# Float32r products with W in two parts, a ring of 24 tiles, and register loops, in a batched x·W with row sums

## The chip, the cores and the metric

One core of one Trainium2 chip. The metric is the time of one execution on the device, in microseconds (us), as the median of several runs.

## What is computed

```python
entities = jnp.einsum('be,le->bl', entity_idxs, W)     # x: 1024 x 12500 of 0.0 and 1.0, W: 128 x 12500
s = jnp.sum(entity_idxs, axis=1)
s_safe = jnp.where(s != 0, s, 1.0)
scale = jnp.where(s != 0, 1.0 / s_safe, 1.0)
return entities * scale[:, None]                       # y: 1024 x 128, all float32
```

## The kernel before, in words

The host lays out x transposed, so that the contraction (12500 entities) lies on the partitions: one tile is 128 entities, with 1024 columns of x and 128 columns of W beside them, 1152 float32 words per partition (`ROW`), 0.590 MB. There are 97 full tiles and one short one of 84 rows. TensorE takes 128 columns of x as the stationary operand and the tile's W as the moving one; the eight groups of 128 rows of the result are the eight banks of `acc`, and every tile adds to all eight. So a tile is eight products, `multiply` (L495), and there are 784 in all.

x holds 0 and 1, which are exact in bfloat16, so the top halves of its words are used in place, with no copy (`top`, L114). W is split into three bf16 parts (`PARTS`), and one column of ones gives the row sums, 385 columns. ScalarE makes the first and the second part (`top_part` L293, `mid_part` L296) and VectorE the remainders: `rest_of` (L369) writes W minus its top half to `w_rest`, `lo_part` (L372) the third part. The split runs one unit of three tiles ahead of the products: the W beside a unit's x belongs to the next unit.

Since x might hold words that aren't exact in bf16, each unit's low halves are summed (`low_sum`, L305 on ScalarE and L383 on VectorE): VectorE takes three quarters of the columns (`DVE_WORDS`), ScalarE one. At the end the sums are reduced to `any_low`, a product of one column spreads it, `inexact` is set, and all engines read it: if it is not zero, a second, full float32 computation follows. With these data it does not.

SP issues all loads. 90 tiles come in 35 pieces (`PIECES`) of 4, 3, 2 and 1 tiles into a ring of 18 tiles, `xw`; a piece may be issued when the unit that it overwrites has been multiplied and checked by both engines (L236 to L238). GpSimd waits for each piece and raises one semaphore per ring slot (L218 to L220). A head tile with the W of the first unit, `xw_head`, comes before the ring; the last six tiles come bank by bank, `x_final`, with three of their W tiles, `w_alone`, apart. Loading the last tiles by bank lets bank 0 finish first: `finish` (L448) on VectorE reads the row sum, adds the three parts out of PSUM (`add_parts` L443), and inverts; GpSimd, ScalarE and at last VectorE (L467) scale, and SP stores `y` in five transfers.

The orders are written out by hand: on each engine one loop over rounds of six units (`Fori`, L330, L414, L513), with the last round of ScalarE and VectorE unrolled, then the ends. The wait ahead of a unit's products and that ahead of the ring's reuse are

```python
wait_split(unit_split(SLOTS * i + s))
for j in range(UNIT):
    pe.wait_ge(slot_in[UNIT * s + j], i + 1)
    mm = multiply(top(unit_x(s))[:, j, :], parts[:, s, j, :])
```

Of the kernel before, what the change touches and what calls it, by code (L numbers as in the profile page):

```python
# [6 lines left out]
F32 = mybir.dt.float32  # L7
BF16 = mybir.dt.bfloat16
# [7 lines left out]
LOW, TOP = 0, 1  # L16
PARTS = 3
# [4 lines left out]
UNIT = 3  # L22
SLOTS = 6
RING = SLOTS * UNIT
ROUNDS = 5
UNITS = ROUNDS * SLOTS
LOOP = UNITS * UNIT
PIECES = (3, 3, 4, 4, 4,
          4, 4, 4, 3, 3,
          4, 4, 4, 3, 3,  # L30
          3, 3, 3, 3, 2, 2, 2,
          2, 2, 2, 2, 2, 1, 1, 1, 1, 1, 1, 1, 1)

LAST = 6
FINAL = tuple((b, 0, LAST) for b in range(7)) + ((7, 0, 4), (7, 4, LAST))

CHECKED = ((0, 2), (2, 4), (4, 6), (6, 7), (7, 8), (8, 9))
# [3 lines left out]
POOL_PAIRS = 2  # L41

ALONE = LAST - UNIT


def edges(short, B, L):

    shapes = [(P, B + (1 + UNIT) * L), (short, B + L), (P, ALONE * L)]
    shapes += [(P, (j1 - j0) * P) for _, j0, j1 in FINAL]
    at, table = 0, []  # L50
    for rows, cols in shapes:
        table.append((at, rows, cols))
        at += rows * cols
    return table


def rec_kernel(nc, loop, ends, out, E):
# [3 lines left out]
    short = E - (1 + LOOP + LAST) * P  # L61
    table = edges(short, B, L)
    ONES = PARTS * L
    N = ONES + 1
    NF, NC = len(FINAL), len(CHECKED)
    CHECKS = 2 + UNITS + NC

    DVE_WORDS = 3 * B // 4
    FIRST_TILE = [sum(PIECES[:k]) for k in range(len(PIECES))]
    assert 0 < short <= P and N < 512 and sum(PIECES) == LOOP and SLOTS % 2 == 0  # L70
# [11 lines left out]
    with ExitStack() as ctx:  # L82
# [7 lines left out]
        xw_head = sb("xw_head", [P, B + (1 + UNIT) * L], F32)  # L90
        xw_short = sb("xw_short", [P, ROW], F32)
        w_alone = sb("w_alone", [P, ALONE * L], F32)
        x_final = sb("x_final", [P, BANKS, LAST, P], F32)
        w_rest = sb("w_rest", [P, 4, UNIT * L], F32)
        parts_head = sb("parts_head", [P, 1, N], BF16)
        parts_short = sb("parts_short", [P, 1, N], BF16)
        parts = sb("parts", [P, SLOTS, UNIT, N], BF16)
        parts_alone = sb("parts_alone", [P, ALONE, N], BF16)
        low_max = sb("low_max", [P, 2 * CHECKS], F32)
        dve_out = sb("dve_out", [P, 2, UNIT * DVE_WORDS // 2], BF16)  # L100
        act_out = sb("act_out", [P, 2, 2 * LAST * P], BF16)
# [8 lines left out]
        def half(words, dt, h):  # L110

            return words.bitcast(dt).rearrange("p j (f h) -> p j f h", h=2)[:, :, :, h]

        def top(words):  # L114
            return half(words, BF16, TOP)

        def low(words):
            return half(words, U16, LOW)
# [4 lines left out]
        def unit_x(s, c0=0, c1=B):  # L123

            return xw[:, s * UNIT:(s + 1) * UNIT, c0:c1]

        def unit_w(s):
            return xw[:, s * UNIT:(s + 1) * UNIT, B:ROW]

        WHOLE = 1 + LOOP + LAST
# [4 lines left out]
        head_in = sem("head_in")  # L137
        short_in = sem("short_in")
        piece_in = [sem(f"piece_in_{k}") for k in range(len(PIECES))]
        slot_in = [sem(f"slot_in_{j}") for j in range(RING)]  # L140
        final_in = [sem(f"final_in_{k}") for k in range(NF)]
        ones_set = sem("ones_set")
        rest_done = sem("rest_done")
        top_parts_done = sem("top_parts_done")
        lo_done = sem("lo_done")
        alone_in = sem("alone_in")
        alone_rest_done = sem("alone_rest_done")
        alone_top_parts_done = sem("alone_top_parts_done")
        alone_lo_done = sem("alone_lo_done")
# [25 lines left out]


        SHORT_SPLIT, HEAD_SPLIT, UNIT_0_SPLIT = 1, 2, 3

        def unit_split(u):
            return u + 3  # L180


        SHORT_REST, HEAD_REST, UNIT_0_REST, ALONE_REST = 3, 2, 0, 3

        w_head = xw_head[:, B:ROW]
        w_unit_0 = xw_head[:, ROW:ROW + UNIT * L]

        def used(u):

            return u + 7  # L190


        out_pairs = out.rearrange("(p b) l -> p b l", b=BANKS)
# [7 lines left out]

        DVE_CHECKS = 3

        def dve_share(c):

            return last_words(c).shape[1] // (2 if c + 1 < DVE_CHECKS else 4) if c < DVE_CHECKS else 0

        @block.gpsimd
        def _(pool):
            nc.gpsimd.memset(parts_head[:, :, ONES:N], 1.0)  # L210
            nc.gpsimd.memset(parts_short[:, :, ONES:N], 1.0)
            nc.gpsimd.memset(parts[:, :, :, ONES:N], 1.0)
            nc.gpsimd.memset(parts_alone[:, :, ONES:N], 1.0)
# [15 lines left out]
        def _(sp):  # L229
            sp.dma_start(xw_short[0:short, :], edge(1)).then_inc(short_in, 16)  # L230
            sp.dma_start(xw_head[:, :], edge(0)).then_inc(head_in, 16)  # L231
# [8 lines left out]
            sp.dma_start(w_alone[:, :], edge(2)).then_inc(alone_in, 16)  # L240
# [51 lines left out]
        def _(act):  # L292
# [41 lines left out]
            for s in range(SLOTS):  # L334
                unit_parts(ROUNDS - 1, s)
                if s + 1 < SLOTS:
                    unit_check(ROUNDS - 1, s)
# [263 lines left out]
```

## Time and profile before

| | |
|---|---|
| median of 3 runs | 147.78 us (147.65 to 148.23) |
| the profiled execution: its own time | 147.63 us |
| the profiled execution: its span, first to last instruction | 145.8 us |
| TensorE products busy | 133.4 us, 785 of them |
| TensorE weight loads busy | 76.6 us |
| VectorE busy | 82.8 us, 159 instructions |
| ScalarE busy | 66.9 us, 148 instructions |
| moved by DMA | 58.18 MB, mean 399 GB/s |

A time of one execution stands 1.83 us above its span. Products are pipelined: a single one is recorded at 328 ns, while the distance from one to the next is shorter; only that distance tells what a product costs in a stream. The share of busy time is an average over the span.

### The profile page before, as it was taken

To read this page: it belongs to the slowest core of one execution; us is meant where nothing else is said; L and a number is where in the kernel's file an instruction comes from. 1 tells how busy PE (TensorE), PEld (TensorE's weight loads), DVE (VectorE), ACT (ScalarE), POOL (GpSimd) and SP (SyncE) were. 2 spreads that over 40 slices of the span, in tenths; PEclk is the share of its full clock that TensorE was granted. 3 is DMA by queue.
4 is the path that set the end of the run, shared out by engine and by line. 5 is a ranking of instruction groups with operands and counts; after the bars stand their busy time and mean duration, and the time that the engine had idled before them with its cause. 6 is when DMAs were issued, how large, how long until landed. Compare 5 with 4: busy or idle time off the path is not lost.

```text
span 145.8 us, 2417 instructions
## 1 busy us (share of the span) xinstructions
PE 133.4 (91%) x785; PEld 76.6 (53%) x785; DVE 82.8 (57%) x159; ACT 66.9 (46%) x148; POOL 2.9 (2%) x14
## 2 busy tenths in 40 slices
PE   0599969599999999989999999999999999999990
PEld 0245635355555555545656655565556655565550
DVE  0445642529716596462479655566381837566894
ACT  3444540508504565252267533445461715456682
POOL 1000000000000000000000000000000000000060
PEclk9999999999999999999999999999999999999999
DMA  4999999999999999999999999999999999999913
GB/s 145 420 425 460 410 415 454 415 415 440 437 410 436 426 425 427 450 415 425 418 428 425 428 423 425 432 422 422 420 427 414 432 403 417 410 404 401 385 65 108
DMA packets 7447, 58.18 MB, mean 399 GB/s; under 512 B 830, under 2 KB 1726, under 8 KB 3986
## 3 DMA queue, kind: packets, MB, share of 16 engines
q1 hardware_dynamic: 7442, 58.13, 95.8%
q14 instruction: 4, 0.03, 0.1%
q8 instruction: 1, 0.02, 0.0%
HBM read 57.60 MB, written 0.52 MB: 399 GB/s over the span
## 4 chain that ended last, share of the span: by engine, by line
PE 53%; DMA 42%; SPq 2%; DVE 1%; issue 1%; POOLq 0%
PE acc L493 53%; DMA xw<-loop 42%; SPq L239 1%; DVE y_sum L444 0%; SPq L230 0%; SPq L231 0%; DVE any_low L472 0%; DVE row_sum L438 0%; PE acc L539 0%; DVE inexact L474 0%; DVE row_sum L441 0%; POOLq L220 0%; DVE y L467 0%
## 5 line engine op out<-in xcount | busy, mean ns | idle before, releaser
L493 PE MATMUL acc<-parts,xw 128*128 128x385 bf16 x720 | 120.0, 328 | 3.9 <-POOLq L220 3.5
L493 PEld LDWEIGHTS acc<-parts,xw 128*128 128x128 bf16 x720 | 69.6, 98 | 54.4 <-POOLq L220 6.1
L370 DVE TENSOR_TENSOR w_rest<-xw 128x384 f32<-128x384 f32 x30 | 16.7, 558 | 51.9 <-POOLq L220 51.9
L294 ACT ACTIVATE parts<-xw 128x384 bf16<-128x384 bf16 x30 | 15.7, 525 | 65.0 <-POOLq L220 63.0
L385 DVE SCALAR_TENSOR_TENSOR dve_out<-xw 128x1152 bf16<-128x1152 uint16 x30 | 40.6, 1352 | 0.0
L307 ACT ACTIVATE act_out<-xw 128x768 bf16<-128x768 uint16 x30 | 24.8, 827 | 0.0
L374 DVE TENSOR_TENSOR parts<-w_rest 128x384 bf16<-128x384 f32 x31 | 17.4, 561 | 2.9
L298 ACT ACTIVATE parts<-w_rest 128x384 bf16<-128x384 bf16 x31 | 16.3, 527 | 4.9 <-DVE w_rest L370 3.1
L493 PE MATMUL acc<-parts_short,xw_short 84*128 84x385 bf16 x8 | 2.7, 522 | 5.3 <-ACT parts_short L298 5.3
L307 ACT ACTIVATION_READ_ACCUMULATOR act_out<-xw (+1 forms) x30 | 5.6, 186 | 0.0
L307 ACT ACTIVATE act_out<-x_final 128x768 bf16<-128x768 uint16 (+3 forms) x6 | 4.7, 779 | 1.5 <-issue 1.5
L493 PE MATMUL acc<-parts,x_final 128*128 128x385 bf16 x24 | 5.2, 326 | 0.0
L225 POOL TENSOR_SCALAR y<-y_sum,row_sum 128x128 f32<-128x128 f32 x4 | 2.4, 604 | 138.3 <-DVE row_sum L441 138.3
L493 PE MATMUL acc<-parts_alone,x_final 128*128 128x385 bf16 x24 | 5.1, 326 | 0.0
L493 PEld LDWEIGHTS acc<-parts_short,xw_short 84*128 84x128 bf16 x8 | 1.0, 140 | 6.2 <-issue 6.2
L444 DVE TENSOR_REDUCE y_sum<-acc 128x256 f32<-128x768 f32 (+1 forms) x5 | 3.9, 787 | 0.0
L493 PEld LDWEIGHTS acc<-parts_alone,x_final 128*128 128x128 bf16 x24 | 2.3, 97 | 1.9 <-ACT parts_alone L298 0.4
L493 PEld LDWEIGHTS acc<-parts,x_final 128*128 128x128 bf16 x24 | 2.3, 98 | 1.6
L493 PE MATMUL acc<-parts_head,xw_head 128*128 128x385 bf16 x8 | 2.8, 528 | 0.0
L370 DVE TENSOR_TENSOR w_rest<-xw_short 84x128 f32<-84x128 f32 x1 | 0.3, 288 | 4.4 <-DMA xw_short<-ends 4.4
L385 DVE DVE_READ_ACCUMULATOR dve_out<-xw (+1 forms) x30 | 2.5, 84 | 0.0
L385 DVE SCALAR_TENSOR_TENSOR dve_out<-x_final 128x384 bf16<-128x384 uint16 (+1 forms) x3 | 1.6, 536 | 0.6 <-issue 0.6
(42 smaller groups left out, 17.0 us busy)
## 6 DMA issues: line engine op xcount, KB each, us to landing
xw<-loop SPq DMA_DIRECT2D x9, 2304.0 KB, 19.1
xw<-loop SPq DMA_DIRECT2D x10, 1728.0 KB, 19.2
xw<-loop SPq DMA_DIRECT2D x8, 1152.0 KB, 18.4
xw<-loop SPq DMA_DIRECT2D x8, 576.0 KB, 19.2
x_final<-ends SPq DMA_DIRECT2D x7, 384.0 KB, 14.6
xw_head<-ends SPq DMA_DIRECT2D x1, 768.0 KB, 4.9
out<-y SPq DMA_DIRECT2D x3, 128.0 KB, 1.7
xw_short<-ends SPq DMA_DIRECT2D x1, 378.0 KB
```

The costliest lines, as they stand in the source:

```text
L225: nc.gpsimd.tensor_scalar(y[:, b, :], y_sum[:, b, :], row_sum[:, b, 1:2], None, ALU.mult).then_inc(y_pool_ready, 1)
L239: sp.dma_start(xw[:, j:j + n, :], piece(k)).then_inc(piece_in[k], 16)
L294: nc.scalar.activation(parts[0:rows, :, 0:L], top(words), ACT.Copy)
L298: return nc.scalar.activation(parts[0:rows, :, L:2 * L], rest, ACT.Copy)
L307: return nc.scalar.activation(tiles(act_out[0:rows, buf, 0:n * f], n), low(words), ACT.Copy, accum_out=low_max[0:rows, bass.ds(CHECKS + co ...
L370: return nc.vector.tensor_tensor(tiles(w_rest[0:rows, buf, 0:n * L], n), words, top(words), ALU.subtract)
L374: return nc.vector.tensor_tensor(parts[0:rows, :, 2 * L:3 * L], words, top(words), ALU.subtract)
L385: return nc.vector.scalar_tensor_tensor(tiles(dve_out[0:rows, buf, 0:n * f // 2], n), low(words[:, :, 0:f // 2]), 0.0, low(words[:, :, f / ...
L444: return nc.vector.tensor_reduce(y_sum[:, b0:b1, :], acc[:, b0:b1, 0:ONES].rearrange("p b (k l) -> p b l k", k=PARTS), AX.X, ALU.add)
L493: return nc.tensor.matmul(acc[:, b, 0:N], x, parts, start=first, stop=last)
```

## The change

- Every product is in float32r (a 4-byte type of TensorE). W has two parts, made by VectorE alone: a copy of W to float32r (`high`), and W minus that (`split`). With two columns of ones the moving operand has 258 columns in place of 385.
- x must be written as float32r before TensorE may read it: ScalarE copies it from `xw` to `x_ring`, a ring of 4 tiles (two units of two tiles), and that is all it does until the end. The last tiles' x goes to `x_last` in nine copies.
- VectorE checks all the low halves in the loop, and six of the eight banks at the end; ScalarE checks two banks. Two of VectorE's checks stand behind `y`.
- The ring has 24 tiles. The first 72 tiles come in pieces of 6, twenty more in 5, 4, 3, 2, 2, 1, 1, 1, 1; the last five by bank. There is no head tile; the W of a tile is beside its x, and `w_last` holds the W of the last five.
- A ring slot is free when VectorE has checked it and ScalarE has copied it; products don't matter. GpSimd raises one semaphore, `tiles_in`, by the number of tiles of a piece.
- The loops go over units by registers: ring slots are addressed by a register (`bass.ds`), and in the last 20 tiles `unit_singly` waits, copies and splits tile by tile.

```diff
-LOW, TOP = 0, 1
-PARTS = 3
-UNIT = 3
-SLOTS = 6
-RING = SLOTS * UNIT
...
-LAST = 6
+LOW = 0
+SUM = 2
+UNIT = 2
+SLOTS = 2
+DEEP = SLOTS * UNIT
+RING = 24
+PIECE = 6
+MAIN = 3 * RING
+TAIL = (5, 4, 3, 2, 2, 1, 1, 1, 1)
+PIECES = (PIECE,) * (MAIN // PIECE) + TAIL
+LAST = 5
...
-POOL_PAIRS = 2
+POOL_PAIRS = 3
+DVE_CHECKS = 6
...
-    ONES = PARTS * L
-    N = ONES + 1
+    N = SUM + 2 * L
...
+        x_ring = sb("x_ring", [P, DEEP, B], F32R)
+        parts = sb("parts", [P, DEEP, N], F32R)
+        x_last = sb("x_last", [P, BANKS, LAST, P], F32R)
+        parts_last = sb("parts_last", [P, LAST, N], F32R)
...
             for k, n in enumerate(PIECES):
                 pool.wait_ge(piece_in[k], 16)
-                for j in range(n):
-                    pool.sem_inc(slot_in[FIRST_TILE[k] % RING + j], 1)
+                pool.sem_inc(tiles_in, n)
...
-                last_unit = (FIRST_TILE[k] + n - 1) // UNIT
-                if last_unit >= SLOTS:
-                    sp.wait_ge(products_done, used(last_unit - SLOTS))
-                    sp.wait_ge(dve_checked, used(last_unit - SLOTS))
-                    sp.wait_ge(act_checked, used(last_unit - SLOTS))
+                last_tile = FIRST_TILE[k] + n - 1
+                if last_tile >= RING:
+                    sp.wait_ge(dve_checked, used((last_tile - RING) // UNIT))
+                    sp.wait_ge(x_ready, in_ring(last_tile - RING))
...
         @block.scalar
...
+            def unit(base, i, s):
+                u = base // UNIT + SLOTS * i + s
+                act.wait_ge(tiles_in, UNIT * u + UNIT)
+                act.wait_ge(products_done, used(u - SLOTS))
+                at = DEEP * i + slot(s)
+                nc.scalar.activation(x_ring[:, slot(s):slot(s) + UNIT, :], xw[:, bass.ds(at, UNIT), 0:B],
+                                     ACT.Copy).then_inc(x_ready, UNIT)
...
+            with act.Fori(0, MAIN // RING) as r:
+                with act.Fori(0, RING // DEEP) as i:
+                    for s in range(SLOTS):
+                        unit(RING * r, i, s)
...
+            for k, (b, j0, j1) in enumerate(FINAL):
+                act.wait_ge(final_in[k], 16)
+                nc.scalar.activation(x_last[:, b, j0:j1, :], x_final[:, b, j0:j1, :],
+                                     ACT.Copy).then_inc(x_last_ready, 1)
...
+            check(6)
             scale(3)
+            check(7)
         @block.vector
...
+            def split(words, parts, count, rows=P):
+                nc.vector.tensor_copy(parts[0:rows, :, SUM:SUM + L], words).then_inc(high_done, 1)
+                dve.wait_ge(high_done, count)
+                return nc.vector.tensor_tensor(parts[0:rows, :, SUM + L:N], words,
+                                               parts[0:rows, :, SUM:SUM + L].bitcast(F32), ALU.subtract)
...
+            def unit(base, i, s):
+                u = base // UNIT + SLOTS * i + s
+                dve.wait_ge(tiles_in, UNIT * u + UNIT)
+                dve.wait_ge(products_done, used(u - SLOTS))
+                at = DEEP * i + slot(s)
+                split(xw[:, bass.ds(at, UNIT), B:ROW], parts[:, slot(s):slot(s) + UNIT, :],
+                      u + 2).then_inc(parts_ready, UNIT)
+                check_unit(u, i, s)
...
             check(0)
             check(1)
+            check(2)
             finish(0)
-            check(2)
+            check(3)
             finish(1)
...
                                     ALU.mult).then_inc(y_last_ready, 1)
+            check(4)
+            check(5)
...
+            with pe.Fori(0, LOOP // DEEP) as i:
                 for s in range(SLOTS):
-                    wait_split(unit_split(SLOTS * i + s))
                     for j in range(UNIT):
-                        pe.wait_ge(slot_in[UNIT * s + j], i + 1)
-                        mm = multiply(top(unit_x(s))[:, j, :], parts[:, s, j, :])
+                        t = DEEP * i + slot(s) + j
+                        pe.wait_ge(parts_ready, in_ring(t))
+                        pe.wait_ge(x_ready, in_ring(t))
+                        mm = multiply(x_ring[:, slot(s) + j, :], parts[:, slot(s) + j, :])
                     mm.then_inc(products_done, 1)
```

On TensorE, the head of the program and one unit of the loop stood as follows before (a row is an instruction with its output, its inputs, its columns and what it waits for; x8 says how many alike follow one another):

```order
L493 MATMUL acc<-parts_head,xw_head 128x385 [waits lo_done,top_parts_done,head_in]
L493 MATMUL acc<-parts_head,xw_head 128x385 x7
L513 UNCONDITIONAL_BRANCH
L513 ISA
L517 REGISTER_ALU [waits lo_done,top_parts_done]
L493 MATMUL acc<-parts,xw 128x385 [waits slot_in_0]
L493 MATMUL acc<-parts,xw 128x385 x7
L493 MATMUL acc<-parts,xw 128x385 [waits slot_in_1]
```

and in the changed program, from the first products to the third tile of the loop:

```order
L432 MATMUL acc<-parts,x_ring 128x258 [waits parts_ready,x_ready]
L432 MATMUL acc<-parts,x_ring 128x258 x7
L444 UNCONDITIONAL_BRANCH
L444 ISA
L432 MATMUL acc<-parts,x_ring 128x258 [waits x_ready,parts_ready]
L432 MATMUL acc<-parts,x_ring 128x258 x7
L448 REGISTER_ALU
L432 MATMUL acc<-parts,x_ring 128x258 [waits x_ready,parts_ready]
L432 MATMUL acc<-parts,x_ring 128x258 x7
```

The stationary operand is now read from the copy `x_ring`, and each tile waits for ScalarE's copy and VectorE's split instead of for the landing; the loop holds four tiles, not eighteen.

On VectorE, one unit of the loop before (the first row is the remainder, the second the third part, the last the check):

```order
L370 TENSOR_TENSOR w_rest<-xw 128x384 [waits top_parts_done]
L380 REGISTER_ALU [waits products_done]
L374 TENSOR_TENSOR parts<-w_rest 128x3x128 [waits rest_done]
L411 REGISTER_ALU
L385 ISA [waits dve_checked]
L385 SCALAR_TENSOR_TENSOR dve_out,low_max<-xw 128x1152
```

and one unit of the changed loop:

```order
L339 REGISTER_ALU [waits tiles_in]
L314 ISA [waits products_done]
L314 COPY parts<-xw 128x2x128
L315 REGISTER_ALU
L316 TENSOR_TENSOR parts<-xw,parts 128x2x128 [waits high_done]
L321 ISA [waits dve_checked]
L321 ISA
L321 SCALAR_TENSOR_TENSOR dve_out,low_max<-xw 128x1024
```

The split now stands ahead of the check of the same two tiles, and the copy into `parts` waits for the products two units back, where before only the third part did, five units back.

## Rows read from the trace of the kernel before

**Rows 1.** The page, part 1: busy us, share of the span and instructions.

```profile
PE 133.4 (91%) x785; PEld 76.6 (53%) x785; DVE 82.8 (57%) x159; ACT 66.9 (46%) x148; POOL 2.9 (2%) x14
```

**Rows 2.** The page, part 3: the input queue, and what HBM gave.

```profile
q1 hardware_dynamic: 7442, 58.13, 95.8%
...
HBM read 57.60 MB, written 0.52 MB: 399 GB/s over the span
```

**Rows 3.** Stretches (us): length, busy per engine (instructions), clock, DMA share, GB/s.

```profile
0.00:8.00 8.00, 2.75 (x9) 1.34 (x10) 2.39 (x7) 3.70 (x9) 0.53 (x10) 1.00 0.78 290
...
40.00:60.00 20.00, 19.85 (x121) 11.45 (x120) 12.44 (x22) 9.38 (x22) 0.00 (x0) 1.00 1.00 427
...
120.00:130.00 10.00, 10.00 (x63) 5.97 (x61) 6.63 (x11) 5.63 (x12) 0.00 (x0) 1.00 1.02 412
```

**Rows 4.** Short stretches around the end of the stream, same columns.

```profile
136.00:137.00 1.00, 1.00 (x8) 0.60 (x7) 0.61 (x3) 0.48 (x3) 0.00 (x0) 1.00 1.04 402
...
138.00:138.50 0.50, 0.50 (x5) 0.30 (x4) 0.50 (x2) 0.00 (x0) 0.00 (x0) 1.00 0.92 330
...
139.00:139.50 0.50, 0.50 (x5) 0.30 (x4) 0.50 (x5) 0.50 (x1) 0.50 (x2) 1.00 0.18 64
```

**Rows 5.** The transfers of x_final: issues (last starts at 129.4), and the last one's landing.

```profile
L242 SPq DMA_DIRECT2D x_final<-ends x9: 365/1185/3201, 118.5 to 129.4; - x9
...
x_final<-ends SPq DMA_DIRECT2D x1, 128.0 KB, 11.2
```

**Rows 6.** The chain that ended last: start us, us, what.

```profile
73.77 61.02 PE acc L493 x371
...
134.81 7.59 PE acc L493 x45
```

**Rows 7.** Groups by shape: busy us, mean ns, then idle before.

```profile
L493 PEld LDWEIGHTS acc<-parts,xw 128*128 128x128 bf16 x720 | 69.6, 98 | 54.4 <-POOLq L220 6.1 <-issue 2.4 <-ACT parts L298 0.5
L385 DVE SCALAR_TENSOR_TENSOR dve_out<-xw 128x1152 bf16<-128x1152 uint16 x30 | 40.6, 1352 | 0.0
L307 ACT ACTIVATE act_out<-xw 128x768 bf16<-128x768 uint16 x30 | 24.8, 827 | 0.0
...
L370 DVE TENSOR_TENSOR w_rest<-xw 128x384 f32<-128x384 f32 x30 | 16.7, 558 | 51.9 <-POOLq L220 51.9
...
L444 DVE TENSOR_REDUCE y_sum<-acc 128x256 f32<-128x768 f32 x3 | 2.8, 946 | 0.0
...
L307 ACT ACTIVATE act_out<-x_final 128x1152 bf16<-128x1152 uint16 x1 | 1.2, 1164 | 1.0 <-issue 1.0
...
L385 DVE SCALAR_TENSOR_TENSOR dve_out<-xw_head 128x384 bf16<-128x384 uint16 x1 | 0.6, 550 | 0.0
```

**Rows 8.** VectorE in order of time, one unit: start us, us, what.

```profile
51.36 0.56 DVE L370 TENSOR_TENSOR w_rest<-xw 128x384 f32<-128x384 f32 x1
52.02 0.56 DVE L374 TENSOR_TENSOR parts<-w_rest 128x384 bf16<-128x384 f32 x1
52.50 1.35 DVE L385 SCALAR_TENSOR_TENSOR dve_out<-xw 128x1152 bf16<-128x1152 uint16 x1
53.78 0.08 DVE L385 DVE_READ_ACCUMULATOR dve_out<-xw  x1
53.78 0.55 DVE L370 TENSOR_TENSOR w_rest<-xw 128x384 f32<-128x384 f32 x1
```

**Rows 9.** DMA between 24 and 26.5 us: the instruction queue (packets, MB, share).

```profile
q8 instruction: 1, 0.02, 2.7%
```

**Rows 10.** In order of time, the last instructions of VectorE.

```profile
143.42 0.23 DVE L472 TENSOR_REDUCE any_low<-low_max 128x1 bf16<-128x76 f32 x1
...
143.91 0.14 DVE L474 TENSOR_SCALAR inexact<-acc 1x1 int32<-1x1 f32 x1 [0.26 <-PE acc L539]
```

**Rows 11.** In order of time, early weight loads; in brackets the idle time before.

```profile
5.53 0.15 PEld L493 LDWEIGHTS acc<-parts_short,xw_short 84*128 84x128 bf16 x1 [0.17 <-issue]
5.85 0.15 PEld L493 LDWEIGHTS acc<-parts_short,xw_short 84*128 84x128 bf16 x1 [0.17 <-issue]
```

More of the change, by code:

```diff
@@ L7 @@
 F32 = mybir.dt.float32
+F32R = mybir.dt.float32r
 BF16 = mybir.dt.bfloat16
@@ L292, in _ @@
         def _(act):
-            def top_part(words, parts, rows=P):
-                nc.scalar.activation(parts[0:rows, :, 0:L], top(words), ACT.Copy)
-            def mid_part(parts, n, buf, rows=P):
-                rest = top(tiles(w_rest[0:rows, buf, 0:n * L], n))
-                return nc.scalar.activation(parts[0:rows, :, L:2 * L], rest, ACT.Copy)
-            def split(words, parts, n, buf, count, rows=P):
-                top_part(words, parts, rows)
-                act.wait_ge(rest_done, count)
-                mid_part(parts, n, buf, rows).then_inc(top_parts_done, 1)
@@ L314, in _ @@
-            split(tiles(w_unit_0, UNIT), parts[:, 0, :, :], UNIT, UNIT_0_REST, UNIT_0_SPLIT)
-            act.wait_ge(ones_set, 1)
-            low_sum(tiles(xw_short[0:short, DVE_WORDS:B], 1), 1, 1, rows=short).then_inc(act_checked, 5)
-            low_sum(tiles(xw_head[:, DVE_WORDS:B], 1), 0, 0).then_inc(act_checked, 1)
-            def unit_parts(i, s):
-                u = SLOTS * i + s
-                act.wait_ge(slot_in[UNIT * s + UNIT - 1], i + 1)
-                act.wait_ge(products_done, used(u + 1 - SLOTS))
-                split(unit_w(s), parts[:, (s + 1) % SLOTS, :, :], UNIT, (s + 1) % 2, unit_split(u + 1))
@@ L325, in unit_check @@
-            def unit_check(i, s):
-                u = SLOTS * i + s
-                act.wait_ge(act_checked, used(u - 2))
-                low_sum(unit_x(s, DVE_WORDS), u + 2, (s + 1) % 2).then_inc(act_checked, 1)
-            with act.Fori(0, ROUNDS - 1) as i:
-                for s in range(SLOTS):
-                    unit_parts(i, s)
-                    unit_check(i, s)
[L334 to L337, printed above, removed]
@@ L428, in check @@
+            with dve.Fori(0, MAIN // RING) as r:
+                with dve.Fori(0, RING // DEEP) as i:
+                    for s in range(SLOTS):
+                        unit(RING * r, i, s)
+            dve.wait_ge(w_last_in, 16)
+            split(w_last[:, :, :], parts_last[:, :, :], MAIN // UNIT + 2).then_inc(parts_last_ready, 1)
+            with dve.Fori(0, sum(TAIL) // DEEP) as i:
+                for s in range(SLOTS):
+                    unit_singly(MAIN, i, s)
             def check(c):
@@ L512, in _ @@
-            multiply(top(tiles(xw_head[:, 0:B], 1))[:, 0, :], parts_head[:, 0, :]).then_inc(products_done, 1)
-            with pe.Fori(0, ROUNDS) as i:
+            pe.wait_ge(x_ready, 1)
+            pe.wait_ge(parts_ready, 1)
+            multiply(x_ring[0:short, SHORT_SLOT, :], parts[0:short, SHORT_SLOT, :],
+                     first=True).then_inc(products_done, 2)
+            with pe.Fori(0, LOOP // DEEP) as i:
                 for s in range(SLOTS):
-                    wait_split(unit_split(SLOTS * i + s))
@@ L524, in _ @@
             for k, (b, j0, j1) in enumerate(FINAL):
-                pe.wait_ge(final_in[k], 16)
-                order = [*range(ALONE, LAST), *range(ALONE)] if k == 0 else [*range(j0, j1)]
-                for n, j in enumerate(order):
-                    if k == 0 and j == ALONE:
-                        wait_split(unit_split(UNITS))
-                    if k == 0 and j == 0:
-                        pe.wait_ge(alone_top_parts_done, 1)
-                        pe.wait_ge(alone_lo_done, 1)
-                    x = half(x_final[:, b, j:j + 1, :], BF16, TOP)[:, 0, :]
-                    mm = product(b, x, last_parts(j), last=j1 == LAST and n == len(order) - 1)
+                pe.wait_ge(x_last_ready, k + 1)
@@ L535, in _ @@
+                for j in range(j0, j1):
+                    mm = product(b, x_last[:, b, j, :], parts_last[:, j, :], last=j == LAST - 1)
                 if j1 == LAST and any(b + 1 == end for _, end in PAIRS):
```

250 lines of the change are left out of this document (86 added, 164 removed).

## The prediction

> **What bounds the kernel now.** I read the engine shares first: TensorE is busy for 91% of the span, VectorE for 57%, ScalarE for 46% [rows 1]. The DMA rows stand beside them: the input queue fills 95.8% of sixteen engines, and HBM gives 57.60 MB [rows 2]. So two resources are nearly full, and the shares alone do not say which one sets the end. By stretches, the stream runs at 427 GB/s in mid-span, 412 where pieces are one or two tiles, about 402 in the final x, and after 138 us it thins from 330 to 64 GB/s while TensorE stays full [rows 3, 4]. The last x transfer is issued at 129.4 us and takes 11.2 to land, so at 140.6 us [rows 5]. The chain of waits then gives the order: from 73.8 us it is one run of 371 products in 61.02 us, and after a short wait 45 products to 142.4 us [rows 6]. **The stream paces the first half; from 74 us on TensorE is the end, 1.8 us behind the last data.** One product with its weight load costs 61.02 / 371 = 0.164 us, 385 columns; the loads (98 ns each) lie beside the products [rows 6, 7]. A tile of x and W is 0.590 MB, 1.38 us of stream at 427 GB/s, against 8 x 0.164 = 1.32 us of TensorE: almost a tie.
>
> **TensorE, removed and added.** 784 products of 385 bf16 columns become 784 of 258 float32r columns (8 on the short tile, 736 in the loop, 40 at the end). No row of this kernel shows a float32r product. Low bound: columns as now, load hidden, 258 / 385 x 0.164 = 0.110 us. High bound from rows: the load in front of each product, 0.098 + 0.110 = 0.208 us. The stream allows 1.38 / 8 = 0.172 us. I take 0.110, since the nearest rows, the loads of now, lie wholly beside products, and a float32r product is still longer than they are. TensorE then works 0.9 us per tile and waits for data. The words of a float32r load are twice as wide, and that is what could break this. The Trainium skill (TensorE: Matmul & The Clock Gate, Weight-path perf modes) says that fast weight load is on only for types other than FP32, and under LDWEIGHTS gives columns / 1.2, so 107 ns: an estimate by that page is 0.11 us with the load hidden and 0.217 in series, which speaks against the change only in series.
>
> **ScalarE.** It loses two W parts and a share of the check per unit, and gains one copy of 2048 elements per two tiles. From 827 ns for 768 elements and 1164 for 1152 [rows 7] the slope is 0.88 ns, so 1.95 us per unit of two tiles, where the stream takes 2.76. Hidden. The ring for TensorE has two units: a copy waits for the products two units back, but 1.95 + 16 x 0.110 is under 2 x 2.76, so it closes no loop. If TensorE fell to the high bound it would hide the copies altogether.
>
> **VectorE.** Per unit of two tiles: a copy and a subtraction of 256 elements and a check of 1024. An operation of 384 elements takes 558 ns, the check 1352 ns for 1152 elements and 550 for 384 [rows 7], so about 0.42, 0.42 and 1.22 us. In the steady run a dependent operation starts 0.66 us after a 0.56 us one (0.10 for the semaphore), the next independent one 0.08 early, and the unit repeats after 2.42 us with register steps in between that cost nothing [rows 8]. So 0.42 + 0.10 + 0.34 + 1.14 = **2.0 us per unit against 2.76**; hidden. In the tail, with tiles split singly, 2 x 0.6 + 1.14 = 2.3 per unit, against 2.8. The split of w_last (640 elements) puts 1.7 us between them, which ten tail units repay. The copy may go faster than a subtraction, so 0.42 is its upper bound, and below it nothing is won while the stream leads.
>
> **Stream.** SP no longer waits for products, only for the check and the copy. A piece of 6 tiles takes 8.3 us to arrive and 3 x 2.0 to be used; with four pieces in the ring three are always under way. No starvation, so the stream keeps its pace: 2.32 MB by 8 us (290 GB/s [rows 3]); the 42.86 MB to the end of the twelfth piece at 427, so 102.9 us; 12.1 MB of tail and w_last at about 420, so 131.8 us; 2.62 MB of final x at 402, so **138.3 us**. That is where the stream thins now [rows 4], so the stream gives nothing back; larger pieces and smaller cancel within 0.3 us. The first six tiles land at about 11.7 us, later than the first tiles now, which costs nothing while TensorE has slack of a third.
>
> **The late packet.** In the last 2 us the stream is thin: 64 GB/s is what two or three of sixteen engines give at full pace, so some are behind the others (140.6 against 138.5). One instruction packet of 16 KB on queue 8 stands between 24 and 26.5 us [rows 9], and I read it as the code of TensorE, which had then run 104 products with their loads, 208 instructions, and holds more in its queue. From there the lateness could stay with its engine to the end. The changed loop holds 32 products in place of 144, and up to its last product the program of TensorE is 80 pairs of load and product, some 175 instructions; the next block would be asked for at the end or not at all. The Trainium skill (Runtime: NRT & Kernel Launch, Instruction fetch mechanics) has blocks of 16 KiB, 256 instructions, fetched in sequence over a DMA queue; the row agrees in size. I take the lateness as gone; its price, 2.0 us, is a rival.
>
> **The end, on VectorE.** The last tile of the loop lands at 131.8. From there VectorE does in series: its split 0.6, the check 1.14, checks 0 to 2 (320 elements) 3 x 0.52, finish of bank pairs 3 x 1.05, one more check 0.55, two single banks 2 x 0.65, y 0.3: 8.6 us, so 140.4. The reduction of a pair over 3 parts, 768 elements, takes 946 ns [rows 7]; over 2 parts I take 0.70, and 0.42 for a single bank. ScalarE's last copy and bank 7's products are done by about 139.3, so VectorE leads. Then checks 4 and 5, placed behind y, 1.1: 141.5. Now the row from any_low to inexact takes 0.63 (143.42 to 144.05), and the span ends 1.78 later [rows 10]: 143.9. Some dozen handovers of 0.05 us, as the rows between show, add 0.6: 144.5. The profiled run took 147.63 for a span of 145.8, so 1.8 around it: 146.3; with the rounding of these sums **146.2 us**. The median of before is 147.78, 0.15 over the profiled one, so the forecast is 1.1% faster.
>
> **Rivals.** (1) **The lateness stays** (another fetch, or a cause that isn't code): all landings 1.6 to 2.0 later, 147.9 us, no change. For: all transfers from 25 us on seem to carry it. (2) **Weight load in series, or of wide words**: the slower side. TensorE starts at 11.7 with 776 products; at 0.208 us they end at 173.1, VectorE and the rest need 4.5, around it 1.8: 179 us. It decides above 0.172 us a product; at 0.172 itself the time is 11.7 + 133.5 + 6.3 = 151.5. For: the load has no row. Against: loads of now take 98 ns and hide. (3) **Four passes** for each product: 776 x 0.44 = 341, so 359 us. [...] (4) **The clock**: the early loads are 0.32 us apart, half speed, though the recorded clock is 1.00 [rows 11]. TensorE was then idle before; after the change it rests a third of the time. At that level a product is 0.215 us, over the stream's 0.172, so in mid-span it would fill up and recover; falling at the end, banks take 1.08 us against 0.82 of landing, 2.1 us in all: 148.3 or a little more.
>
> **How the numbers follow.** Forecast 0.57, lateness 0.18, weight load 0.16, four passes 0.03, clock 0.06. The forecast's own spread is 145.2 to 147.5: VectorE's copy at half its price and no handovers below, tail units of 2.6 us above. The range goes to 151.0, products just under the break-even, and leaves out the rest of (2) and (3). A change under 0.5% (0.74 us, 147.04 to 148.52) cannot be told from none. Faster: nine tenths of the forecast, 0.50; same: the rest of it and most of (1), 0.25; slower: (2), (3), most of (4) and a little of (1), 0.25.
>
> **What would show it.** Right: product spacing 0.11 us with loads beside; TensorE idle a third, waiting on ScalarE or VectorE copies; x_final landing near 138.5 with no thin end; VectorE leading the chain from 132 us. Wrong: TensorE at 99% and its products leading the chain from the first piece on (2, 3); a thin end and the same landing of 140.6 (1); spacings of 0.215 in the last 10 us (4). VectorE units above 2.76 us would refute the hidden split.

## The result, and the profile after

The changed kernel takes **146.76 us** (median of 20 runs, 146.50 to 147.34) against 147.72 for the one before in the same sessions (20 runs): a ratio of 0.9942, with an interval of 0.9934 to 0.9951. That is 0.6% faster, clear of noise, inside the range and 0.6 us above the forecast of 146.2. The profiled span is 144.5 us against 145.8. Of these 1.3 us the time of the same executions keeps 1.1 (147.63 - 146.51): 2.0 us stand around the span now, 1.8 before. The profiled execution is one of the fastest; the median is 0.25 above it.

The page of the changed kernel, parts 1 and 3 (busy us, share and instructions; then DMA queues by packets, MB and share):

```profile
PE 106.5 (74%) x785; PEld 99.7 (69%) x785; DVE 97.0 (67%) x243; ACT 97.3 (67%) x72; POOL 4.1 (3%) x14
...
q1 hardware_dynamic: 5282, 58.13, 95.5%
q14 instruction: 1, 0.01, 0.0%
HBM read 57.60 MB, written 0.52 MB: 402 GB/s over the span
```

TensorE fell from 91% to 74% [rows 1], VectorE and ScalarE rose to 67%, and the input queue is as full as before [rows 2]. The q8 instruction packet [rows 9] is no longer in the span.

The chain that ended last (start us, us, what):

```profile
43.97 26.15 DMA xw<-loop
...
76.81 26.15 DMA xw<-loop
...
105.61 26.58 DMA xw<-loop
...
133.57 5.29 PE acc L432 x38
138.88 0.35 DVE row_sum L374 x2
...
141.19 0.92 DVE dve_out L321 x4
142.19 0.22 DVE any_low L411
```

Where the chain before had 371 products in a row [rows 6], it now runs through the transfers to 132.2 us; TensorE holds only its last 5.3 us.

The groups by shape (busy us, mean ns, idle before and what ended it):

```profile
L432 PE MATMUL acc<-parts,x_ring 128*128 128x258 f32 x736 | 98.8, 291 | 28.1 <-ACT x_ring L265 27.0 <-ACT x_ring L274 0.7 <-DVE parts L316 0.2
L432 PEld LDWEIGHTS acc<-parts,x_ring 128*128 128x128 f32 x736 | 92.8, 194 | 34.1 <-issue 32.0 <-DVE parts L316 1.7
L265 ACT ACTIVATE x_ring<-xw 128x2048 fp32r x36 | 67.8, 1911 | 36.0 <-POOLq L186 26.1 <-PE acc L432 9.9
```

and in order of time TensorE and VectorE in mid-span:

```profile
56.01 4.09 PE L432 MATMUL acc<-parts,x_ring 128*128 128x258 f32 x32 [1.71 <-ACT x_ring L265]
...
53.92 0.29 DVE L314 CAST parts<-xw 128x256 fp32r x1 [1.81 <-POOLq L186]
54.32 0.42 DVE L316 TENSOR_TENSOR parts<-xw,parts 128x256 fp32r<-128x256 f32 x1
54.66 1.22 DVE L321 SCALAR_TENSOR_TENSOR dve_out<-xw 128x1024 bf16 x1
55.81 0.08 DVE L321 DVE_READ_ACCUMULATOR dve_out<-xw  x1
55.81 0.29 DVE L314 CAST parts<-xw 128x256 fp32r x1
```

To get a product's distance, take the last product's own duration off the run and divide by the number less one: (4.09 - 0.29) / 31 = **0.123 us**, against 0.164 [rows 6]. A load lasts 0.194 us, twice a load of before, and longer than the distance, so two are under way at a time. VectorE's unit repeats after 55.81 - 53.92 = 1.89 us, ScalarE's copy takes 1.91; the stream brings a unit in 2.74.

The end of the stream. Short stretches (length, busy per engine, clock, DMA share, GB/s), the issues of x_final (last start 128.1) and the last one's landing:

```profile
137.00:138.00 1.00, 1.00 (x8) 0.68 (x6) 1.00 (x6) 0.84 (x2) 0.83 (x2) 1.00 0.51 169
138.00:138.50 0.50, 0.50 (x5) 0.50 (x5) 0.38 (x2) 0.50 (x1) 0.50 (x2) 1.00 0.04 12
...
L207 SPq DMA_DIRECT2D x_final<-ends x9: 1057/2793/4582, 106.0 to 128.1; - x9
...
x_final<-ends SPq DMA_DIRECT2D x1, 64.0 KB, 10.7
```

The last x has landed at 138.8 us, where it was 140.6 [rows 5]. The trace records when each of the sixteen DMA engines delivers its part of a transfer. For the last transfer of x, and for how far its slowest engine is behind the median engine (the ninth of the sixteen to deliver):

```
                 median engine   slowest engine   behind by
before           139.0           140.6            1.6
changed          138.0           138.8            0.8
```

So in this trace, of 1.8 us, **1.0 is a faster stream** and **0.8 less lateness** of one engine. The first holds up better than the second. In eight other traces with the same pieces (among them a second one of this kernel, changed_again) the median engine delivers the last x at 138.0 to 138.2 us in six, at 138.5 in changed_again, and at 141.1 in one_part, where the stream waits for TensorE; but the slowest engine is 0.7 to 1.6 us behind in them, 1.1 in changed_again. From the last landing to the end of the span it took 5.2 us before and 5.7 now: the net is 1.3 us of span.

### The profile page after: what moved, and what is told of

It is laid out like the page before. It is cut to its first block, busy times and chain, and to the rows that moved or that the text cites. A ratio compares the mean times of both kernels' runs of the same rounds, so it can differ in the third digit from the quotient of the medians.

```text
span 144.5 us, 2881 instructions
## 1 busy us (share of the span) xinstructions
PE 106.5 (74%) x785; PEld 99.7 (69%) x785; DVE 97.0 (67%) x243; ACT 97.3 (67%) x72; POOL 4.1 (3%) x14
## 4 chain that ended last, share of the span: by engine, by line
DMA 79%; PE 7%; ACT 5%; DVE 3%; issue 2%; SPq 1%; DVEq 1%; ACTq 0%; POOLq 0%
DMA xw<-loop 79%; PE acc L432 7%; ACT x_ring L265 4%; SPq L203 1%; DVE dve_out L321 1%; DVE y_sum L380 1%; ACT x_ring L274 1%; DVEq L356 0%; DVE parts L314 0%; DVE row_sum L374 0%; SPq L196 0%; DVEq L355 0%; DVE parts L316 0%; DVE any_low L411 0%; DVE row_sum L377 0%
## 5 line engine op out<-in xcount | busy, mean ns | idle before, releaser
L432 PE MATMUL acc<-parts,x_ring 128*128 128x258 f32 (+1 forms) x744 | 100.9, 292 | 33.9 <-ACT x_ring L265 27.0
L432 PEld LDWEIGHTS acc<-parts,x_ring 128*128 128x128 f32 (+1 forms) x744 | 94.6, 195 | 39.9 <-issue 32.0
L265 ACT ACTIVATE x_ring<-xw 128x2048 fp32r x36 | 67.8, 1911 | 36.0 <-POOLq L186 26.1
L321 DVE SCALAR_TENSOR_TENSOR dve_out<-xw 128x1024 bf16 x46 | 56.1, 1220 | 0.0
L314 DVE CAST parts<-xw 128x256 fp32r (+1 forms) x56 | 15.1, 269 | 34.8 <-POOLq L186 25.6
L316 DVE TENSOR_TENSOR parts<-xw,parts 128x256 fp32r<-128x256 f32 (+1 forms) x56 | 21.2, 379 | 4.7 <-DVE parts L314 0.3
L274 ACT ACTIVATE x_ring<-xw 128x1024 fp32r x20 | 19.6, 1049 | 4.3 <-POOLq L186 4.3
L287 ACT ACTIVATE x_last<-x_final 128x640 fp32r<-128x640 f32 (+2 forms) x9 | 5.8, 674 | 0.3
L432 PE MATMUL acc<-parts_last,x_last 128*128 128x258 f32 x40 | 5.6, 290 | 0.0
L432 PEld LDWEIGHTS acc<-parts_last,x_last 128*128 128x128 f32 x40 | 5.0, 189 | 0.5 <-ACT x_last L287 0.5
## 6 DMA issues: line engine op xcount, KB each, us to landing
xw<-loop SPq DMA_DIRECT2D x4, 576.0 KB, 26.5
```

Of the source, the lines that this page charges most:

```text
L265: nc.scalar.activation(x_ring[:, slot(s):slot(s) + UNIT, :], xw[:, bass.ds(at, UNIT), 0:B], ACT.Copy).then_inc(x_ready, UNIT)
L274: nc.scalar.activation(x_ring[:, slot(s) + j:slot(s) + j + 1, :], xw[:, bass.ds(at, 1), 0:B], ACT.Copy).then_inc(x_ready, 1)
L287: nc.scalar.activation(x_last[:, b, j0:j1, :], x_final[:, b, j0:j1, :], ACT.Copy).then_inc(x_last_ready, 1)
L314: nc.vector.tensor_copy(parts[0:rows, :, SUM:SUM + L], words).then_inc(high_done, 1)
L316: return nc.vector.tensor_tensor(parts[0:rows, :, SUM + L:N], words, parts[0:rows, :, SUM:SUM + L].bitcast(F32), ALU.subtract)
L321: return nc.vector.scalar_tensor_tensor(tiles(dve_out[0:rows, buf, 0:n * f // 2], n), low(words[:, :, 0:f // 2]), 0.0, low(words[:, :, f / ...
```

## The experiments

All ratios are to the kernel before; the changed kernel's is 0.9942 (0.9934 to 0.9951).

**small_pieces.** Is the stream faster because of its larger transfers?

```diff
-PIECE = 6
+PIECE = 3
```

> The changed kernel with the first 72 tiles in pieces of 3 in place of 6; nothing else. Theory (each transfer has a fixed cost of its own in the stream): twelve more transfers cost 12 x 0.075 = 0.9 us, read from the distance of landings before (5.49 us for 4 tiles, 1.43 for 1); the last x lands 0.9 us later, at about 139.7, and the time is 147.6 us, no longer faster than before. Rival (the stream's pace is by bytes alone, and the gain came from TensorE): 146.8 us, landings unchanged.

Measured 147.75 us, ratio 1.0002 (0.9984 to 1.0021): no gain is left. The median engine delivers the last x at 138.8, 0.8 us later than in the changed kernel, near the 0.9 expected; the slowest one at 140.2, as the rows say (128.4 + 11.8):

```profile
L207 SPq DMA_DIRECT2D x_final<-ends x9: 713/2387/7501, 106.3 to 128.4; - x9
...
x_final<-ends SPq DMA_DIRECT2D x1, 64.0 KB, 11.8
```

With lighter products and small pieces the kernel is no faster than before. The cost of a transfer shows best inside one trace: the median engine delivers pieces of 3 tiles 4.14 us apart, pieces of 6 in the changed kernel 8.21 apart, so two small ones take 0.08 us more than a large one. In this profiled run one engine was also 1.5 us late from the first piece on, with no instruction packet near it, so lateness has other sources too, and the 0.7 us by which it exceeds the changed kernel's is part of what was lost. The expectation had no such term; that it came within 0.2 us of the time doesn't show that transfers took all of it.

The granted clock fell here too: it is 0.92 to 0.97 on average in all twelve executions, and in the trace it falls several times to half in the loop. For instance, a stretch, the products in order of time and the loads by shape from 33.5 to 35.3 us:

```profile
33.50:35.30 1.80, 1.80 (x10) 1.80 (x10) 0.99 (x2) 0.89 (x1) 0.00 (x0) 0.50 0.94 399
...
33.21 2.35 PE L432 MATMUL acc<-parts,x_ring 128*128 128x258 f32 x10
...
L432 PEld LDWEIGHTS acc<-parts,x_ring 128*128 128x128 f32 x10 | 2.3, 332 | 0.0
```

There products follow at (2.35 - 0.42) / 9 = 0.214 us and a load takes 332 ns, against 0.123 us and 189 ns at the full clock. The chain that ended last runs through transfers for 78% of the span all the same, and at the end the clock was 1.00: the slack of the light product paid for these stretches.

**long_loop.** Does the fetch of code make an engine late? TensorE's loop body written out four times:

```diff
-            with pe.Fori(0, LOOP // DEEP) as i:
-                ...
+            with pe.Fori(0, 5) as i:
+                for k in range(4):
+                    four_tiles(4 * i + k)
+            for k in range(20, LOOP // DEEP):
+                four_tiles(k)
```

> The changed kernel with the loop of TensorE written out four times in its body and three times behind it, so that its program passes 256 instructions early; the same products, waits and data. Theory (the fetch of a 16 KB block of code makes one DMA engine late for good): an instruction packet of queue 8 appears in the span, one engine's part of every later transfer lands 1.6 us behind the others in place of 0.8, and the time rises by 0.8 us or so, to 147.6. Rival (the lateness has another cause): 146.8 us, the last landing at 138.8 as now.

Measured 147.33 us, ratio 0.9964 (0.9947 to 0.9981), 0.57 us above the changed kernel by the medians and 0.3 by the ratios, whose intervals just touch (0.9947 against 0.9951). The page's queues, and the landing (129.1 + 10.6 = 139.7):

```profile
q8 instruction: 2, 0.03, 0.1%
q14 instruction: 1, 0.01, 0.0%
...
L207 SPq DMA_DIRECT2D x_final<-ends x9: 1052/2920/4582, 107.6 to 129.1; - x9
...
x_final<-ends SPq DMA_DIRECT2D x1, 64.0 KB, 10.6
```

Both packets of queue 8 are back. The first starts at 31.7 us; the piece that landed at 29 us had its slowest engine 0.24 us behind, the one at 37 us 1.70, and it stays at 1.65 to 1.75 to the last transfer. In the changed kernel as it is, the one packet of queue 14 (8 KB, at 117.4 us) does the same on a smaller scale: 0.29 behind at 116 us, 0.86 at 120. In wide_products below that packet comes later, at 123.7 us, and the lateness with it: 0.12 behind at 123 us, 1.13 at 126. The median engine delivers the last x at 138.1 here, as in the changed kernel, so nothing but lateness was added. The theory holds for the landings, with a 16 KB block at 1.5 us on its engine and an 8 KB one at 0.6 to 1.0; in time the cost is 0.3 to 0.6 us, less than the 0.8 expected.

**wide_products.** Does TensorE's time matter, and what is a float32r product's cost?

```diff
-    N = SUM + 2 * L
+    N = SUM + 3 * L
...
+            nc.gpsimd.memset(parts[:, :, SUM + 2 * L:N].bitcast(F32), 0.0)
```

> The changed kernel with 128 columns of zeros added to the moving operand, 386 columns in all; they are not read at the end. Theory (TensorE is off the path but for the last products; the product takes its columns): the distance of products goes from 0.123 to about 0.161 us, a unit of two tiles to 2.6 us against the stream's 2.74, and only the end is longer: from the copy of the last tile on, 48 products x 0.038 = 1.8 us, so 148.5 us. Rival (weight loads of 4-byte words set the distance at 0.123 or more whatever the columns): distance well under 0.16 and 147 us.

Measured 161.01 us, ratio 1.0902 (1.0858 to 1.0945): my price was 12.5 us too low.

```profile
49.84 12.38 PE L434 MATMUL acc<-parts,x_ring 128*128 128x386 f32 x69
```

The distance is (12.38 - 0.34) / 68 = 0.177 us, not 0.161. Against 0.123 at 258 columns that is 128 columns in 0.054 us, which is 2.4 GHz, and a fixed **0.016 us per product**. The bf16 product of before has 385 / 2.4 = 0.160 and 0.004. At 0.177 TensorE is above the stream's 0.172 and leads from the first piece to the end: 776 products in 139.6 us from 15.0 us on, some of the first ones 0.321 us apart. Three float32r parts would not have done.

**bf16_two.** The same two parts in bf16; W's third part is left out.

```diff
-        x_ring = sb("x_ring", [P, DEEP, B], F32R)
-        parts = sb("parts", [P, DEEP, N], F32R)
+        x_ring = sb("x_ring", [P, DEEP, B], BF16)
+        parts = sb("parts", [P, DEEP, N], BF16)
```

> The changed kernel with ScalarE and VectorE writing x and the two parts of W as bf16 in place of float32r (W then keeps only its two upper parts; the third is left out); same columns, same waits. Theory: the distance of products falls from 0.123 to 0.110 us (258 / 385 of 0.164), since a bf16 load is 98 ns against 195; in the loop that is hidden, at the end 48 x 0.013 = 0.6 us at most: 146.2 to 146.8 us. Rival (the type decides nothing, not even the distance): distance 0.123, 146.8 us.

Measured 146.57 us, ratio 0.9911 (0.9883 to 0.9939). TensorE in order of time, and its loads:

```profile
56.34 3.72 PE L432 MATMUL acc<-parts,x_ring 128*128 128x258 bf16 x32 [2.18 <-ACT x_ring L265]
...
L432 PEld LDWEIGHTS acc<-parts,x_ring 128*128 128x128 bf16 x736 | 73.6, 104 | 53.9 <-issue 34.7 <-DVE parts L316 5.4
```

Distance (3.72 - 0.29) / 31 = 0.111 us, as expected: float32r costs 0.012 us more per product and 0.09 more per load. In the time that is 0.2 us, within the interval's width: the loop hides it. It also hides a clock that was 0.94 to 0.95 on average in all six executions, with four falls to half in the loop.

**before_big.** Would the kernel before have gained from larger transfers?

```diff
-PIECES = (3, 3, 4, 4, 4,
-          4, 4, 4, 3, 3,
-          4, 4, 4, 3, 3,
-          3, 3, 3, 3, 2, 2, 2,
+PIECES = (3, 3, 6, 6,
+          6, 6, 6,
+          6, 6, 6,
+          6, 4, 3, 3, 2,
```

> The kernel before with its 90 ring tiles in 28 pieces, most of 6 tiles, in place of 35; nothing else. Theory (bf16 products of 0.164 us keep TensorE so close to the stream that it can't use a faster one): the last x lands 0.5 us earlier, but TensorE waits longer for each whole piece of 6 and ends no earlier; 147.4 to 148.2 us. Rival (the gain was the transfers' size alone, whatever TensorE does): 147.1 us, as much under before as seven transfers at 0.075 us give.

Measured 150.55 us, ratio 1.0182 (1.0163 to 1.0200). Slower than either theory said. One stretch (busy per engine, clock, DMA share, GB/s) and some pieces of the chain:

```profile
20.00:40.00 20.00, 16.89 (x88) 9.45 (x89) 9.40 (x16) 7.29 (x16) 0.00 (x0) 0.83 1.02 437
```

```profile
23.11 26.25 PE acc L493 x144
49.36 0.02 issue
49.38 16.16 DMA xw<-loop
...
73.71 16.45 DMA xw<-loop
...
90.26 55.31 PE acc L493 x336
145.57 0.03 issue
```

The stream's median engine ends at 138.7 in place of 139.0, but TensorE ends at 145.6 in place of 142.4. It waited for whole pieces around 20 us, and the granted clock of that stretch is 0.83 on average: after the wait part of the products ran at the lower of the two levels, 1.2 in place of 2.4 GHz, and 144 products took 26.25 / 144 = 0.182 us each. But this did not set the end. The chain goes back to transfers at 49, 65 and 73 to 90 us, so by then TensorE had caught up and was waiting for data again. What set the end is the last large piece. It has landed whole at 90.2 us, and from there on TensorE has 42 tiles to do, the six of the piece among them: 336 products, 55.3 us. The stream needs only 50.3 us for its last 36 tiles (90.2 to 140.5). The difference, 5.0 us, is how far TensorE ends behind the data, where it was 1.8 before. At 0.164 us a product against the stream's 0.172 it can win back only 0.008 us per product.

**bf16_three.** Products as heavy as before, in the changed kernel's frame (W's third part is zeros).

```diff
-    N = SUM + 2 * L
+    N = SUM + 3 * L
...
-        parts = sb("parts", [P, DEEP, N], F32R)
+        parts = sb("parts", [P, DEEP, N], BF16)
```

> The changed kernel with x and W's parts in bf16 and 128 columns of zeros added, 386 columns: products as heavy as in the kernel before (0.164 us) in the changed kernel's pieces, copies and orders. W keeps two bf16 parts; the third is left out. Theory (the light product is what lets the pieces be large): TensorE starts at 12.5 us and has 776 products, 127.3 us, so it can't end before 139.8 and is never ahead of a piece for long; with some waits for whole pieces it ends some 5 us after the last landing: 149 to 151 us, as the kernel before with large pieces. Rival (large pieces hurt there for another reason, its ring of 18 tiles): 147 to 148 us.

Measured 152.36 us, ratio 1.0314 (1.0299 to 1.0329), 1.4 us over the expected span of times.

```profile
105.22 40.78 PE acc L434 x248
```

The last run of products, 0.164 us each, goes to 146.0 us, 7.0 us after the last landing at 139.1, though the stream is that of the changed kernel. The sum is that of before_big: the last piece of 6 has landed at 102.9 us, ScalarE's copy of its first unit holds the products for another 2.3, and then 31 tiles take 40.8 us where the stream needs 36.1. The granted clock did not fall from 20.7 us on, and the ring has 24 tiles, so neither the clock nor the ring of 18 is needed to explain it. Products of this weight with small pieces were not run in this frame, so how much of the 152.4 us the copy costs and how much the pieces stays open.

**fewer_transfers.** Can the stream be made faster still?

```diff
-PIECES = (PIECE,) * (MAIN // PIECE) + TAIL
+PIECES = (12, 12, 12, 12, 6, 6, 6, 6) + TAIL
-TAIL = (5, 4, 3, 2, 2, 1, 1, 1, 1)
+TAIL = (5, 4, 3, 3, 2, 1, 1, 1)
```

with the order of checks_early below.

> The changed kernel with its first 48 tiles in four pieces of 12, the last twenty in 8 pieces in place of 9, and VectorE's checks 3, 4 and 5 put where it sat idle (0.64 us ahead of the first finish, 0.50 ahead of the third) so that none stands behind y. Theory: five transfers fewer give 5 x 0.075 = 0.4 us, the end 0.3 (as checks_early), so 146.1 us. Rival (a piece of 12 comes too late for the engines to catch up, or only two pieces are under way and the stream pauses): 147 us or more, with a gap in the stream.

Measured 147.94 us, ratio 1.0028 (1.0007 to 1.0048): the rival. In the stretch

```profile
40.00:60.00 20.00, 13.99 (x105) 13.46 (x105) 12.55 (x27) 12.64 (x7) 0.00 (x0) 0.88 0.96 415
```

the DMA share is 0.96 and the clock 0.88: the stream paused, and TensorE slowed. Two pieces of 12 fill the ring; the third lands 17.6 us after the second, where the fourth takes 16.3. The median engine delivers the last x at 138.9, 0.9 us later than with pieces of 6.

**checks_early**, run twice.

```diff
             check(2)
+            check(3)
             finish(0)
-            check(3)
+            check(4)
             finish(1)
+            check(5)
...
-            check(4)
-            check(5)
```

> The changed kernel with VectorE's checks 3, 4 and 5 moved ahead of the first, the second and the third finish. Theory (the end is VectorE's order, with idle of 0.64 and 0.50 us in front of the first and the third finish): any_low starts when ScalarE's last check ends, 0.5 us earlier, the last store of y (landed at 143.8) then ends the span; 0.3 us less, 146.45 us. Rival (the end is set by TensorE and the store alone): 146.76 us.

> The changed kernel with VectorE's checks 3, 4 and 5 moved ahead of the first, the second and the third finish, a second time beside the changed kernel. Theory: 0.2 to 0.3 us under it, 0.992 of before. Rival: no difference.

> The changed kernel as it is, beside the version with early checks on one chip. 146.8 us, 0.994 of before.

Measured 146.61 us, ratio 0.9917 (0.9901 to 0.9933), and in the second session 146.66, 0.9931 (0.9916 to 0.9946), beside the changed kernel's 146.83, 0.9942 (0.9924 to 0.9960). Each time 0.15 us or so under the changed kernel, with intervals that touch or overlap: a gain, if it is one, of half of what I expected. VectorE's last reduction now waits for ScalarE's check:

```profile
142.16 0.21 DVE L410 TENSOR_REDUCE any_low<-low_max 128x1 bf16<-128x55 f32 x1 [0.34 <-ACT act_out L296]
```

**one_part.** What does a shorter moving operand cost? W's lower part is left out of the products.

```diff
-    N = SUM + 2 * L
+    N = SUM + L
```

> The changed kernel with the moving operand cut to the two columns of ones and the upper part of W, 130 columns; the lower part is still made but left out of the products and of the sum. Theory (a float32r product costs its columns at 2.4 GHz and 0.016 us more: 0.123 at 258, 0.177 at 386): distance 0.070 us, or 0.1 if the loads of 0.195 us, two under way at a time, set it; time 146.3 us. Rival (float32r streams slower for short operands, or its load sets 0.123): distance 0.123 or well above; above 0.172 the time is over 150 us.

Measured 186.96 us, ratio 1.2652 (1.2629 to 1.2674).

```profile
49.77 6.60 PE L430 MATMUL acc<-parts,x_ring 128*128 128x130 f32 x30
```

(6.60 - 0.42) / 29 = **0.213 us** for half the columns, against 0.123 for 258. Two readings come to mind. It is near 4 x 130 / 2.4 = 0.217, four times the columns. But it is also the distance of 258 columns at the lower clock (0.214, see small_pieces), and the weight loads speak for this second reading:

```profile
L430 PEld LDWEIGHTS acc<-parts,x_ring 128*128 128x128 f32 x736 | 157.1, 333 | 7.5 <-issue 7.5
```

333 ns is what a load takes at the lower of the two levels (332 in small_pieces at 0.50), not the 189 of the full clock. And the distance is 0.213 from the first products, at 5.7 us, to the last; in the changed kernel the first products, up to 20 us, are 0.214 apart as well, and only then 0.123. This trace has no record of the clock at all; its stretches then show 1.00, as they do ahead of 20 us in the changed kernel, where the engine is at half speed too. So TensorE most likely ran at 1.2 GHz to the end, and four passes at that level would be 0.43 us. At that level 130 columns cost as much as 258, which points at the load, as the rival had it ("its load sets"). What 130 float32r columns cost at 2.4 GHz was not measured, and why the clock never rose here was not found.

## Why the prediction was right, and where it wasn't

- **Which resource leads.** Right: the changed chain goes through transfers to 132 us, and TensorE, VectorE and ScalarE hide in the loop. The units of VectorE (2.0 forecast, 1.89 measured) and ScalarE (1.95, 1.91) were sized well from rows of other shapes.
- **The product.** 0.110 forecast, 0.123 measured. The load was hidden, as taken, though it doubled to 194 ns on average (189 at the full clock); the term that was mis-sized is the fixed part of a float32r product, 0.016 us where I had that of bf16. In the loop it cost nothing. It did at the end: see below. The Trainium skill (TensorE: Matmul & The Clock Gate, LDWEIGHTS) would have 107 ns for such a load; the rows have 194, and the measurement decides. The four passes of the third rival did not occur: 0.123 us at 258 columns, against 0.44. The break-even of the second rival was set too high. It put 151.5 us at a product of 0.172, with TensorE starting at 11.7 us; bf16_three took 152.4 at 0.164 and wide_products 161.0 at 0.177, as TensorE starts at 15.0, behind the first piece and its copy, and has the tiles of a large piece still to do when the next ones land.
- **The stream.** Wrong by its step "the stream gives nothing back; larger pieces and smaller cancel within 0.3 us". It gave back 1.0 us. The places themselves were close: 102.9, 131.8 and 138.3 us in the forecast, 102.7, 131.3 and 138.0 for the median engine. Half of the miss is the place in the kernel before: the thinning at 138.5 us is seen in packets, while the median engine's landing was at 139.0. The rest is the cost of a transfer, a term that the sum did not have: the distance of landings before, 5.49 us for four tiles and 1.43 for one, gives 0.075 us per transfer, and 35 pieces became 21. The 0.08 us between pieces of 3 and of 6 bears this out.
- **The late packet.** The fetch was read rightly: the packet of queue 8 left the span, and long_loop brings both it and its lateness back. Its price was over-sized. I took 2.0 us (a landing at 140.6 less a thinning at 138.5, which are unlike terms) and all of it gone; 1.6 became 0.8 here, 1.1 in changed_again, since the 8 KB packet at 117 us makes an engine late too, and long_loop costs 0.3 to 0.6 us in time.
- **The end.** The step "VectorE leads" missed. VectorE waited 0.64 us ahead of the first finish and 0.50 ahead of the third, as rows of the changed kernel in order of time show:

```profile
136.03 0.35 DVE L374 TENSOR_SCALAR row_sum<-acc 128x1 f32<-128x1 f32 x2 [0.64 <-PE acc L432]
...
138.88 0.35 DVE L374 TENSOR_SCALAR row_sum<-acc 128x1 f32<-128x1 f32 x2 [0.50 <-PE acc L432]
...
140.99 0.29 DVE L404 TENSOR_SCALAR y<-y_sum,row_sum 128x128 f32<-128x128 f32 x1
```

  It was TensorE, behind ScalarE's copy of the last tile, that set y at 141.3. The last product ended at 140.3, where I had 139.3: 48 products at 0.123 in place of 0.110 are 0.6 us of that, and the slowest engine's last landing, at 138.8, is 0.5 later than forecast. My y was 141.0 with handovers, for a last loop tile at 131.8 (132.2 measured).
- **The sum.** The span was forecast at 144.5 us and measured at 144.5, partly by luck. The last landing came 0.5 us late (the stream 0.3 earlier than forecast, the lateness 0.8 where I had none), and the way from there to the end was 0.5 shorter than priced (5.7 against 6.2). What is left between 146.2 and 146.76 lies outside the span: 2.0 us around it in place of 1.8, a median 0.25 above the profiled execution, and 0.1 of rounding.
- **The part that I priced as hidden** was where the change decides. I costed TensorE as a bound that is lifted, and did not see that its slack is what allows pieces of 6 at all. The four corners point to it:

```
                       small pieces        large pieces
heavy products 0.164   before   147.72     before_big  150.55, bf16_three 152.36
light products 0.123   small_pieces 147.75 changed     146.76
```

  The small pieces are mostly 3 or 4 tiles, the large ones 6. Neither part alone gains; large pieces alone lose 2 to 3%. The corner of heavy products and small pieces is the kernel before itself, with its own ring and orders, so the rows of the table differ in more than the weight of a product. That the lightness must come with float32r, and with it ScalarE's copy, no run shows: bf16_two is as fast, but leaves out W's third part.
- Of the rivals, the clock did not fall in the changed kernel's loop once it had risen at 20 us (1.00 in the stretches after that). It did in before_big and fewer_transfers, around a time of 4.1 and 5.4 us in which TensorE stood idle, and in small_pieces and bf16_two, where the longest such times were 2 to 3 us. In all four traces the chain comes back to a transfer that lands after the fall, so the slow products had been made up.

What stays open: why one engine was 1.5 us late from the first piece in small_pieces, and with it how much of that kernel's 1.0 us is transfers and how much lateness. An estimate from long_loop, which has about as much more lateness and the changed kernel's transfers and costs 0.3 to 0.6 us, leaves 0.4 to 0.7 to the transfers. The code of which engine queue 14 fetched at 117 us was not traced.

## What to carry to other kernels

An engine that is within 5% of a stream's pace and has to wait for whole pieces can't use a faster stream: make the engine light first, then make the transfers large. Read the stream from the distance of landings, not from GB/s of a stretch, and look for one DMA engine that is behind the rest, since every later transfer waits for it. Size a new data type by its fixed cost per instruction and by its weight load, not only by columns, and before a distance of products is read as the cost of a shape, look at the duration of a load: it tells at which clock the engine ran, also where the profile has no row of the clock.

## What the runs showed of the hardware

- A float32r product costs 0.016 us beside its columns at 2.4 GHz (0.123 us at 258, 0.177 at 386), a bf16 one 0.004. At the lower clock level 258 columns take 0.214 us, and 130 columns took 0.213 in a run whose loads have the duration of that level.
- A float32r load of 128 columns lasts 189 ns at the full clock and 332 at half, yet at the full clock products of 258 columns follow at 0.123 us.
- A transfer costs the stream about 0.08 us beside its bytes (pieces of 3 tiles 4.14 us apart, of 6 tiles 8.21).
- A block of code fetched over a DMA engine leaves that engine late for all later transfers of the stream: 1.5 us for 16 KB, 0.6 to 1.0 for 8 KB. The Trainium skill (Runtime: NRT & Kernel Launch, Instruction fetch mechanics) calls crossing such a block mostly hidden; for TensorE it was (in long_loop it waits only for ScalarE's copies around the packet at 31.7 us), for the stream it was not.
